# Local attention: the place of the score matmuls in TensorE's list

## The chip, the cores and the metric

The kernel runs on one core of a Trainium2 chip. The metric is the device time in microseconds (us) of one execution. A core has engines that each work through a list of their own in order: TensorE (PE in the rows, its weight loads PEld), VectorE (DVE), ScalarE (ACT), GpSimd (POOL) and SyncE (SP, which here only starts transfers). They meet only in semaphores: an instruction may wait until a counter has reached a value, and raises one when it is done. Whatever stands behind a waiting instruction in the same list waits too.

## The reference, cut to what matters

Four blocks follow one another, each added to the stream and normalised: full attention, a two-layer feed-forward block with local attention, a state-space block and a gated feed-forward block. The change touches the local attention of the second block, which runs twice (DEPTH is 2). The stream has 16 sequences of 256 positions and 128 channels. Each layer does:

```
h = shift_token(x)                     # half of the channels come from the position before
q, k, v = split(h @ wqkv)              # 8 heads of 64 channels
q = l2norm(q) * qs ; k = l2norm(k) * ksc
q, k = rotary_xpos(q, k)               # q * cos * scale + rotate_half(q) * sin * scale
sim = q @ k.T                          # windows of 64: own window and the one before
attn = softmax(where(mask, -inf, sim))
x = x + (attn @ v) @ wo
```

## The kernel before

Everything stays in the core's memory. The function `window_attention(l)` works on tiles of 128 positions, 32 of them (NT), two to a sequence; the tile T that opens a sequence (T even) has 128 keys for each query tile and the other one (T odd) has 192, because it also sees the window before. A tile is worked in two halves of four heads. So there are 64 steps, u = 2T + s with s 0 or 1, and a run in and a run out around them. In every step each engine runs through its own list of pieces, written out by hand in a function `step` for each engine. The helper `pair(lag, f)` runs piece f for the half that is lag steps back. The helper `prep(at, f)` runs f for a whole tile ahead of time: at 5 means in the tile's own first step, at 4 one step before, at 0 five steps before. Tiles 4 to 27 are a hardware loop over groups of four tiles; the rest is written out.

For one half the chain is: `scores` (TensorE, four score matmuls, line 997) - `move` (VectorE, line 913: adds the mask and takes the smallest value) - `exps` (ScalarE, line 836) - `invert` (VectorE, line 919, one step later) - `divide` (GpSimd, line 785) - `turn` (TensorE, line 1008, two steps after the scores) - the copies of the turned weights by VectorE (line 925) and ScalarE (line 843) - `weigh` (TensorE, line 1022, three steps after the scores: the weights times the values) - `out_copy` (ScalarE, line 849) - `out_project` (TensorE, line 1033) - `residual` (VectorE, line 932).

For a tile ahead the chain is: `turn_stream` (TensorE, line 961) - `shift` (VectorE, lines 875 and 876) - `project_qk` (TensorE, line 965, two of its three matmuls) - `squares` (ScalarE, line 806) - `lengths` (VectorE, line 881) - `roots` (ScalarE, lines 811 and 813) - `norm` (VectorE, line 889) - `cosines` (VectorE, line 896) and `sines` (GpSimd, line 775) - `rotate` (VectorE, line 904) - `turn_rotated` 0 for the queries and 1 for the keys (TensorE, line 984) - `queries` and `keys` (ScalarE, lines 822 and 827). `project_v` (the third matmul of line 965) makes the values of the tile, and `values` (ScalarE, line 818) copies them out.

The lists, by even step (s = 0) and odd step (s = 1); a number in brackets is how many steps or tiles away the work belongs:

- TensorE, even: scores, project_qk (T+2), project_v (T), turn (u-2), weigh (u-3). Odd: scores, turn_rotated 0 (T+1), turn (u-2), weigh (u-3), turn_rotated 1 (T+1), turn_stream (T+3), out_project (T-2).
- VectorE, even: invert (u-1), move (u), cosines 1 (T+1), rotate (T+1), copy of turned weights (u-2). Odd: lengths (T+2), invert (u-1), move (u), norm (T+2), cosines 0 (T+2), shift (T+3), residual (T-2), copy of turned weights (u-2), statistics.
- ScalarE, even: exps (u), squares (T+2), copy of turned weights (u-2), values (T), out_copy (u-3). Odd: stream copy (T+3), roots (T+2), queries (T+1), exps (u), copy of turned weights (u-2), out_copy (u-3), keys (T+1).
- GpSimd, even: divide (u-1). Odd: divide (u-1), sines (T+2).

Waits of TensorE that matter: `scores` waits for the keys of the tile (in an even step) and for the four moves of the half before, since its PSUM banks are used again. `turn_rotated` 0 waits for `rotate` of that tile and, because queries, keys and values pass through one PSUM bank (VBANK), for `values` of the tile before. `turn_stream` and `out_project` wait for `norm` (the YBANK order and the QBANK bank). `project_qk` waits for `shift` and for the `residual` of the odd step before.

Of the kernel before, what the change touches and what calls it, by code (L numbers as in the profile page):

```python
# [100 lines left out]
def build(nc, d, out):  # L101
# [18 lines left out]
    with ctx:  # L120
# [23 lines left out]
        def past(e, semaphore, value, alone=False):  # L144

            if not (isinstance(value, int) and value <= 0):
                (wait_alone if alone else lambda e, s, v: e.wait_ge(s, v))(e, semaphore, value)
# [546 lines left out]
        def window_attention(l):  # L694
            c = ExitStack()
            with c:
# [60 lines left out]
                with nc.Block() as block:  # L757
# [197 lines left out]
                    def _(e):  # L955
# [21 lines left out]
                        def turn_rotated(T, m, n):  # L977
                            e.wait_ge(S["r_ready"], T + 1)
                            if n == 0:
                                past(e, S["v_ready"], T)  # L980
                            else:
                                e.wait_ge(S["rT_ready"], 2 * T + 1)
                            for c4 in range(NC):
                                ins = e.transpose(ps[:, VBANK, c4 * P:(c4 + 1) * P],
                                                  RSN[:, m % 2, n * INNER + c4 * P:n * INNER + (c4 + 1) * P], ident[:, :])
                            ins.then_inc(S["rT_psum"], 1)
# [47 lines left out]
                                ins.then_inc(S["o_psum"], 1)  # L1034

                        def step(pair, prep):
                            pair(0, scores)
                            prep(1, project_qk)
                            prep(5, project_v)
                            prep(4, lambda T, m: turn_rotated(T, m, 0))  # L1040
                            pair(2, turn)
                            pair(3, weigh)
                            prep(4, lambda T, m: turn_rotated(T, m, 1))
                            prep(0, turn_stream)
                            pair(4, out_project)
                        run(e, step)

# [812 lines left out]
```

## Time and profile before

| | us |
|---|---|
| three runs, median (lowest, highest) | 1996.74 (1989.34, 1997.27) |
| the profiled execution | 2007.9 |
| its span, first to last instruction | 2006.1 |
| TensorE busy | 1625.5 (81%) |
| VectorE busy | 1572.5 (78%) |
| ScalarE busy | 1441.7 (72%) |
| GpSimd busy | 1165.9 (58%) |
| mean granted TensorE clock | 0.929 |

A timeline row gives the start of a run of like instructions in us from the span's start, its duration, the engine, line and operation, what it writes and reads, how many, and in brackets the idle time before it and who ended it.
### The profile page before, as it was taken

The numbers are of one execution on the slowest core, as the hardware profiler recorded it, in microseconds if no ns is written. First come the engines' busy times: TensorE is split into PE (matmuls) and PEld (weight loads), VectorE is DVE, ScalarE is ACT, GpSimd is POOL, SyncE is SP. The second block draws the span as 40 slices with busy tenths as digits, with TensorE's granted clock in tenths as the row PEclk, the third lists the DMA queues.
The fourth block names the chain that finished last, engine by engine and source line by source line (L and its number), as shares of the span: only waits on it lengthen the run. The fifth ranks groups of instructions, "written<-read, shape, count | busy, mean of one in ns | idle before, by whom it ended". The sixth has DMA issues, their size and how long they took to land. (4 is left out here: it accounts for less than half of the span.)

```text
span 2006.1 us, 45171 instructions
## 1 busy us (share of the span) xinstructions
PE 1625.5 (81%) x12300; PEld 1223.1 (61%) x12300; DVE 1572.5 (78%) x4356; ACT 1441.7 (72%) x4477; POOL 1165.9 (58%) x1700
## 2 busy tenths in 40 slices
PE   2888888894699999997899999894986777777576
PEld 2666666663366666675566666683675565565465
DVE  4887777777699999744899999466739999999744
ACT  2997788887477777643777777546858888888645
POOL 1665555565577777542677777521038888888501
PEclk9998898997799999988899999897969989989888
DMA  5100000000000000000000000000034444444001
GB/s 163 26 2 2 1 2 2 1 1 2 1 2 0 0 0 0 1 1 0 1 1 0 0 0 0 1 1 2 8 105 129 126 126 126 125 125 126 22 12 42
DMA packets 47319, 64.54 MB, mean 32 GB/s; under 512 B 8916, under 2 KB 21184, under 8 KB 47040
## 3 DMA queue, kind: packets, MB, share of 16 engines
q1 hardware_dynamic: 47168, 62.93, 11.2%
q14 instruction: 106, 0.87, 0.1%
q8 instruction: 45, 0.74, 0.1%
HBM read 60.29 MB, written 2.62 MB: 31 GB/s over the span
## 5 line engine op out<-in xcount | busy, mean ns | idle before, releaser
L785 POOL TENSOR_SCALAR w_probs<-w_probs,w_sum 128x192 f32<-128x192 f32 (+1 forms) x512 | 253.1, 515 | 183.5 <-DVE w_sum L919 182.3
L467 POOL TENSOR_SCALAR a_probs<-a_probs,a_sum 128x256 f32<-128x256 f32 x512 | 243.4, 497 | 175.3 <-DVE a_sum L569 175.2
L1500 POOL TENSOR_TENSOR Y<-m_b_rows,m_du 128x1024 f32<-128x1024 f32 x128 | 300.8, 2365 | 68.8 <-PE ps L1666 36.5
L836 ACT ACTIVATE w_probs<-w_scores,w_min 128x192 f32<-128x192 f32 (+1 forms) x512 | 212.1, 417 | 105.7 <-DVE w_min L913 104.8
L508 ACT ACTIVATE a_probs<-a_scores,a_min 128x256 f32<-128x256 f32 x512 | 253.7, 501 | 23.0 <-DVE a_min L563 22.9
L1544 ACT ACTIVATE ps<-m_dt,m_A 128x255 f32 (+1 forms) x512 | 217.4, 471 | 30.3 <-DVE Y L1592 30.0
L563 DVE CUSTOM_DVE_ANT_0 a_scores<-ps,a_dist 128x256 f32<-128x256 f32 x512 | 186.4, 420 | 62.2 <-PE ps L647 36.4
L775 POOL TENSOR_TENSOR w_rs<-w_qk,w_xpos 128x256 f32<-128x256 f32 x256 | 207.4, 840 | 33.0 <-DVE w_qk L889 30.4
L965 PE MATMUL ps<-w_qkv,w_hT 128*128 128x512 f32 x384 | 196.0, 647 | 3.9 <-DVE w_hT L876 3.9
L1666 PE MATMUL ps<-Y,ident 128*128 128x256 f32 x512 | 136.4, 413 | 55.1 <-DVE Y L1598 55.1
L1592 DVE TENSOR_TENSOR_SCAN Y<-ps,Y 128x1024 f32<-128x1024 f32 x64 | 145.8, 2279 | 19.9 <-ACT ps L1544 19.7
L658 PE MATMUL ps<-ident,a_probs 128*128 128x128 f32 x1024 | 151.1, 287 | 11.6 <-POOL a_probs L467 5.3
L1592 DVE TENSOR_TENSOR_SCAN ps<-ps,Y 128x1024 f32<-128x1024 f32 x64 | 145.9, 2279 | 2.6 <-ACT ps L1544 2.4
L1666 PEld LDWEIGHTS ps<-Y,ident 128*128 128x128 f32 x512 | 98.5, 203 | 78.1 <-DVE Y L1598 42.0
L913 DVE CUSTOM_DVE_ANT_0 w_scores<-ps,w_mask 128x192 f32<-128x192 f32 (+1 forms) x512 | 135.1, 320 | 14.1 <-issue 5.4
L658 PEld LDWEIGHTS ps<-ident,a_probs 128*128 128x128 f32 x1024 | 120.0, 147 | 29.7 <-POOL a_probs L467 8.8
L1558 ACT ACTIVATE m_weighed<-ps,m_c_turned 128x256 f32<-128x256 f32 x256 | 106.7, 467 | 31.5 <-issue 20.4
L965 PEld LDWEIGHTS ps<-w_qkv,w_hT 128*128 128x128 f32 x384 | 71.7, 201 | 81.2 <-issue 72.6
L997 PE MATMUL ps<-w_kT,w_qT 64*128 64x192 f32 (+1 forms) x1024 | 106.3, 326 | 12.5 <-ACT w_kT L827 11.1
L1646 PE MATMUL ps<-ident,Y 128*128 128x128 f32 x512 | 86.2, 293 | 35.0 <-ACT m_weighed L1558 18.8
L1022 PE MATMUL ps<-w_probsT,w_v 128*64 128x128 f32 x1536 | 112.1, 281 | 2.4 <-DVE w_probsT L925 2.4
L1008 PEld LDWEIGHTS ps<-ident,w_probs 128*128 128x128 f32 x768 | 89.5, 141 | 36.0 <-issue 29.7
(204 smaller groups left out, 4168.7 us busy)
## 6 DMA issues: line engine op xcount, KB each, us to landing
m_b_rows<-m_bc_rows SPq DMA_DIRECT2D x128, 256.0 KB, 4.3
m_c_rows<-m_bc_rows SPq DMA_DIRECT2D x64, 256.0 KB, 3.2
X<-in_x SPq DMA_DIRECT2D x4, 512.0 KB, 6.7
out_x<-X SPq DMA_DIRECT2D x8, 256.0 KB, 2.6
w_qkv<-in_wqkv SPq DMA_DIRECT2D x2, 768.0 KB, 4.5
a_copies_in<-in_copies SPq DMA_DIRECT2D x1, 1024.0 KB, 6.2
g_w<-in_w SPq DMA_DIRECT2D x2, 341.0 KB
a_rope<-in_rope SPq DMA_DIRECT2D x1, 512.0 KB, 3.9
```

The costliest lines, as they stand in the source:

```text
L467: e.tensor_scalar(pr, pr, SM[:, u, 4 * q + j:4 * q + j + 1], 1.0, ALU.mult, ALU.mult).then_inc(S["n_ready"], 1)
L508: e.activation(PR[:, q % 4, j, :], SBS[:, q % 2, j, :], ACT.Exp, scale=-1.0, bias=MN[:, u, 4 * q + j:4 * q + j + 1], accum_out=SM[:, u, 4 ...
L563: e.tensor_tensor_reduce(SBS[:, q % 2, j, :], ps[:, SBANK + j % 2, j // 2 * SEQ:(j // 2 + 1) * SEQ], dist[:, quads[q][1], :], 2.0 ** (-8.0 ...
L658: ins = e.transpose(ps[:, TBANK + half, at:at + P], PR[:, q % 4, j, kb * P:(kb + 1) * P], ident[:, :])
L775: e.tensor_tensor(dst[:, :, x, :], src[:, :, 1 - x, :], tab[:, x, :].unsqueeze(1).to_broadcast([P, FH, FD // 2]), ALU.mult)\
L785: e.tensor_scalar(pr, pr, SM[:, m, s, j:j + 1], 1.0, ALU.mult, ALU.mult).then_inc(S["n_ready"], 1)
L836: e.activation(PR[:, t, s, j, to:to + n], SBS[:, s, j, 0:n], ACT.Exp, scale=-1.0, bias=MN[:, m, s, j:j + 1], accum_out=SM[:, m, s, j:j + 1 ...
L965: return e.matmul(ps[:, QBANK + n, :], hT[:, m // 2, at:at + P], wqkv[:, n * INNER:(n + 1) * INNER], start=True, stop=True)
L1500: e.tensor_tensor(HB[:, k % NH, :, :, :], BB[:, k, :, :].unsqueeze(2).to_broadcast([P, PN, CH, SEQ]), DU[:, m, :, :].unsqueeze(1).to_broad ...
L1544: e.activation(decay(k)[:, at + 1:at + SEQ], DT[:, ch, bass.ds(i, 1), 1:SEQ].rearrange("p a s -> p (a s)"), ACT.Exp, scale=A[:, ch, n:n + ...
L1592: e.tensor_tensor_scan(h, decay(k), hb, 0.0, ALU.mult, ALU.add).then_inc(R["h_ready"], 1)
L1666: ins = e.matmul(ps[:, ABANK, ch * SEQ:(ch + 1) * SEQ], ident[:, :], HB[:, k % NH, n, ch, :], start=(k == VECTOR[0] and n == 0 and ch == 0 ...
```

## The change

In TensorE's list alone, `scores` moves from the front of the step to the place behind `weigh`. No instruction is added or taken away, and no wait is changed; the lists of the other engines are the same.

```diff
                         def step(pair, prep):
-                            pair(0, scores)
                             prep(1, project_qk)
                             prep(5, project_v)
                             prep(4, lambda T, m: turn_rotated(T, m, 0))
                             pair(2, turn)
                             pair(3, weigh)
+                            pair(0, scores)
                             prep(4, lambda T, m: turn_rotated(T, m, 1))
                             prep(0, turn_stream)
                             pair(4, out_project)
```

TensorE's list before, for the even tile just behind the hardware loop (T = 28), both steps. L997 are the scores (four matmuls), L965 the projections, L1008 turn, L1022 weigh, L984 turn_rotated (queries first, keys second), L961 turn_stream, L1033 out_project:

```order
L997 MATMUL ps<-w_kT,w_qT 128x128 x4
L965 MATMUL ps<-w_qkv,w_hT 128x512 x3
L1008 MATMUL ps<-ident,w_probs 128x128 x8
L1022 MATMUL ps<-w_probsT,w_v 64x128 x4
L997 MATMUL ps<-w_kT,w_qT 128x128 x4
L984 MATMUL ps<-ident,w_rs 128x128 x4
L1008 MATMUL ps<-ident,w_probs 128x128 x8
L1022 MATMUL ps<-w_probsT,w_v 64x128 x8
L984 MATMUL ps<-ident,w_rs 128x128 x4
L961 MATMUL ps<-ident,w_yg 128x128
L1033 MATMUL ps<-w_wo,w_oT 128x128 x4
```

The first L997 opens the even step, and the second one opens the odd step, with the projections, a turn and a weigh between them.

The same tile now, on the same engine:

```order
L965 MATMUL ps<-w_qkv,w_hT 128x512 x3
L1008 MATMUL ps<-ident,w_probs 128x128 x8
L1022 MATMUL ps<-w_probsT,w_v 64x128 x4
L997 MATMUL ps<-w_kT,w_qT 128x128 x4
L984 MATMUL ps<-ident,w_rs 128x128 x4
L1008 MATMUL ps<-ident,w_probs 128x128 x8
L1022 MATMUL ps<-w_probsT,w_v 64x128 x8
L997 MATMUL ps<-w_kT,w_qT 128x128 x4
L984 MATMUL ps<-ident,w_rs 128x128 x4
L961 MATMUL ps<-ident,w_yg 128x128
L1033 MATMUL ps<-w_wo,w_oT 128x128 x4
```

The scores of the even step now stand directly ahead of the turned queries (the first L984), behind the projections. The scores of the odd step stand behind its turn and weigh, with only the turned keys between them and turn_stream.

## Rows read from the trace of the kernel before

**Rows 1.** The page's engine line: busy time, share, instructions.

```profile
PE 1625.5 (81%) x12300; PEld 1223.1 (61%) x12300; DVE 1572.5 (78%) x4356; ACT 1441.7 (72%) x4477; POOL 1165.9 (58%) x1700
```

**Rows 2.** Windows: busy per engine (count), PEclk, DMA; steady part, layer one.

```profile
546.90:836.20 289.30, 276.79 (x2171) 194.37 (x2167) 268.65 (x888) 227.46 (x806) 207.98 (x346) 1.00 0.00 0
```

**Rows 3.** Timeline, TensorE, 620 to 640: start, us, line, tiles, passes, idle.

```profile
620.30 0.60 PE L1008 MATMUL ps<-ident,w_probs 128*128 128x128 f32 x4
...
626.90 0.71 PE L997 MATMUL ps<-w_kT,w_qT 64*128 64x128 f32 x8 [0.25 <-ACT w_kT L827]
627.54 2.84 PE L965 MATMUL ps<-w_qkv,w_hT 128*128 128x512 f32 x6
630.22 1.04 PE L1008 MATMUL ps<-ident,w_probs 128*128 128x128 f32 x8
631.19 0.66 PE L1022 MATMUL ps<-w_probsT,w_v 128*64 128x128 f32 x8
631.77 0.71 PE L997 MATMUL ps<-w_kT,w_qT 64*128 64x128 f32 x8
632.60 0.63 PE L984 MATMUL ps<-ident,w_rs 128*128 128x128 f32 x4
633.07 1.04 PE L1008 MATMUL ps<-ident,w_probs 128*128 128x128 f32 x8
634.03 1.09 PE L1022 MATMUL ps<-w_probsT,w_v 128*64 128x128 f32 x16
635.06 0.66 PE L984 MATMUL ps<-ident,w_rs 128*128 128x128 f32 x4
635.55 0.27 PE L961 MATMUL ps<-ident,w_yg 128*128 128x128 f32 x1
635.66 1.06 PE L1033 MATMUL ps<-w_wo,w_oT 128*128 128x128 f32 x8
636.77 0.92 PE L997 MATMUL ps<-w_kT,w_qT 64*128 64x192 f32 x8
```

**Rows 4.** Timeline, TensorE, 642 to 648.

```profile
646.89 0.71 PE L997 MATMUL ps<-w_kT,w_qT 64*128 64x128 f32 x8 [0.19 <-ACT w_kT L827]
```

**Rows 5.** Timeline, VectorE, 620 to 640.

```profile
627.79 0.29 DVE L913 CUSTOM_DVE_ANT_0 w_scores<-ps,w_mask 128x128 f32<-128x128 f32 x1
...
628.64 0.78 DVE L896 TENSOR_TENSOR w_rc<-w_qk,w_xpos 128x512 f32<-128x512 f32 x1
629.55 1.24 DVE L904 TENSOR_TENSOR w_rs<-w_rc,w_rs 128x1024 f32<-128x1024 f32 x1
630.86 0.69 DVE L925 COPY w_probsT<-ps 128x512 f32<-128x512 f32 x1
...
633.88 1.28 DVE L889 TENSOR_TENSOR w_qk<-ps,w_rn 128x512 f32<-128x512 f32 x2
...
636.87 0.29 DVE L932 TENSOR_TENSOR Y<-ps,Y 128x128 f32 x1 [0.40 <-PE ps L1033]
```

**Rows 6.** Timeline, ScalarE, 620 to 640.

```profile
628.13 0.40 ACT L836 ACTIVATE w_probs<-w_scores,w_min 128x128 f32<-128x128 f32 x1 [1.36 <-DVE w_min L913]
...
629.68 1.06 ACT L806 ACTIVATE w_sq<-ps 128x512 f32<-128x512 f32 x2
631.37 0.60 ACT L843 ACTIVATE w_probsT<-ps 128x512 f32<-128x512 f32 x1 [0.64 <-PE ps L1008]
631.87 0.59 ACT L818 ACTIVATE w_v<-ps 128x512 f32<-128x512 f32 x1
```

**Rows 7.** Timeline, all engines, fill of layer one.

```profile
524.97 0.81 PE L984 MATMUL ps<-ident,w_rs 128*128 128x128 f32 x4 [2.67 <-ACT w_qT L822]
...
527.63 5.05 PE L965 MATMUL ps<-w_qkv,w_hT 128*128 128x512 f32 x6
```

**Rows 8.** Windows around two pauses of TensorE.

```profile
222.00:239.00 17.00, 13.13 (x114) 9.26 (x111) 8.94 (x36) 10.21 (x35) 6.78 (x15) 0.70 0.01 3
520.00:535.00 15.00, 11.18 (x39) 5.40 (x38) 10.70 (x31) 7.78 (x24) 4.42 (x8) 0.71 0.00 0
```

## The prediction

> **What bounds the kernel now.** I read the page's engine line first [rows 1]: no engine is over 81% of the span, so the stage must be looked at by itself. The windows of the steady part of a layer [rows 2] show TensorE busy 276.79 of 289.3 us (96%) and VectorE 268.65 (93%), at the full clock (1.00). Then the timelines of the engines, one tile at a time. TensorE's scores of even steps start at 626.90, 636.77 and 646.89 [rows 3, 4]: two tiles take 19.99 us, 10.0 a tile, and in that time TensorE pauses little, by the rows only before the scores (0.25 and 0.19, ended by the copied keys). So the stage is bound by TensorE's own work with VectorE close behind it, and it works because each engine runs ahead of what the other still has to do: the scores at the front of a step are ready long before VectorE's list comes to its moves.
>
> **The change, part by part.** Nothing is removed and nothing added. What moves is when VectorE gets its scores, and what TensorE is to do behind them. The two lists must now be read as one loop. VectorE's even list is move, cosines, rotate; TensorE's item behind the even scores is the turn of the rotated queries, which waits for that rotate. Its item behind the odd scores is the turned keys, then turn_stream, which waits for norm, which in VectorE's list stands behind the move of the odd scores. So TensorE waits twice in each tile for something that VectorE begins only when TensorE has just handed over scores. Before, the projections, turn and weigh (even) and the queries' turn, turn and weigh (odd) stood between.
>
> I walk through an even tile; zero is the end of its even scores, and a hand-over from engine to engine is taken as 0.15 (TensorE's output matmuls end at 635.66 + 1.06 = 636.72, the residual starts at 636.87 [rows 3, 5]).
>
> VectorE: moves from 0.15, 0.85 long (627.79 to 628.64); from the start of cosines to the end of rotate 2.15 (628.64 to 629.55 + 1.24), so rotate is ready at 3.15 [rows 5].
> ScalarE: exps start 0.34 after the first move, at 0.49, and last 1.55 (628.13 to 629.68); squares 1.06; the copy of turned weights 0.50 until values starts; values 0.59 [rows 5, 6]. That ends at 4.1 to 4.2. Before, exps and values were also in this order, but values had its matmul early and nothing waited for it. Now the queries' turn needs it, because it writes the same bank. It is later than rotate, so it is the wait that ends last.
> TensorE: queries' turn at 4.2, then by starts 0.47, turn 0.96, weigh 1.03, odd scores 0.71 [rows 3]: 7.4. The copy of turned weights that turn needs ends at 0.15 + 0.85 + (630.86 + 0.69 - 628.64) = 3.9 on VectorE, in time. VectorE then has about 1.5 of lengths and inversion (631.55 to 633.88 less 0.85 of moves) and is free at 5.4, so it waits too.
> VectorE: moves at 7.5 to 8.4, norm 1.28 to 9.65 [rows 5].
> TensorE: turn_stream at 9.8, 0.11 later the output matmuls, 1.06, to 10.97 [rows 3]. Residual: 0.15 and 0.29 to 11.4 [rows 5]. project_qk, which waits for it, at 11.56. Before, the even scores stood in this gap. Three projections 2.68 by starts, to 14.24; then the next tile's short turn 0.53 (its duration of 0.60 less the 0.07 by which the next start comes early in the long one), weigh of eight 1.03, scores over 192 keys 0.92 [rows 3]: 16.7.
>
> For the odd tile: moves and exps are 0.25 longer, turn and weigh of the odd step 0.53 and 0.58 in place of 0.96 and 1.03, scores 0.92, and behind the projections 0.96, 0.58 and 0.71. That gives 16.35. The mean is 16.5 against 10.0: 6.5 us a tile. TensorE would be idle 6.9 of it: 4.2 behind the even scores, about 2 before turn_stream, 0.6 before the projections.
>
> GpSimd and the rest of ScalarE have slack in a tile of 16 us, as they had nearly enough in one of 10 (207.98 and 227.46 busy of 289.3 [rows 2]), so I cost them at nothing. The end of the wait for the keys before the scores (0.25 [rows 3]) is a gain of the same edit; it is inside the walk, since that wait no longer ends anything.
>
> There are 31 intervals between even scores in a layer. In the last one there is nothing left to norm, and in the first no turn or weigh; I count 30 full ones. 2 x 30 x 6.5 = 390 us.
>
> **The clock.** At the full clock that would be all. But the trace shows the granted clock fall when TensorE pauses. In the fill of this stage it paused 2.67 us before a turn, and over the 15 us around it was granted 0.71; around another, in the first attention, where it was idle 3.9 of 17 us, it was granted 0.70 [rows 7, 8]. At the lower level six projection passes took 5.05 us against 2.84 [rows 3, 7]. In the changed loop there is a pause of 4.2 and one of 2 in every tile, so I expect such a stretch always. TensorE's work on the chain is 0.47 + 0.96 + 1.03 + 0.71 + 1.17 + 2.68 + 0.53 + 1.03 + 0.92 = 9.5 in an even tile and 8.6 in an odd one, mean 9.05. At 0.71 it takes 12.7, 3.7 more. The bounds: none (the clock stays at 1.00) and 9.05 (always 0.50). I take the value of the two measured stretches. Sum: 60 x (6.5 + 3.7) = 612 us. On the profiled execution's own 2007.9 that is 2620; it lies 11 above the median of the runs, so on the median 1996.74 + 612 = 2609, about 2610.
>
> The Trainium skill, TensorE: Matmul & The Clock Gate, section "HAM oscillation — how this bites in real kernels", says that a loop of short bursts with waits between falls back to the lower clock again and again, so that each burst is run cold. By that rule the second rival below, 2930, is nearer than my value. The trace agrees that a pause costs the clock, but its 0.70 and 0.71 say that the clock came back within the stretch.
>
> **The rivals.**
> 1. The chain closes as I say, but the clock holds: 1996.74 + 390 = 2387. For it: in the steady part the clock is 1.00 in spite of the small pauses [rows 2]. Against it: a pause of 2.67 was enough [rows 7, 8], and 4.2 is longer.
> 2. The clock stays at 0.50 throughout: 60 x (6.5 + 9.05) = 933, so 2930. Against it: after both pauses TensorE came back to the full clock, and the projections, turn, weigh and scores are 5 us of work without a wait.
> 3. Only the first wait closes, the second is covered (norm is ready when the keys' turn ends, because VectorE gets ahead). Then a tile loses the 4.2 less the 0.25 it paused before, about 4: 60 x 4 = 240, so about 2240. Against it: norm stands behind the move in VectorE's list, and the odd scores end right before it.
> 4. Not slower. The scores' wait for the keys goes under the projections: 0.25 of idle before the scores [rows 3] in each of 62 tiles, 15 us, 1981. It decides the time if, when the even scores end, rotate and values have already run. For it: before, the queries' turn started 1.8 us after rotate had ended (630.79, 632.60 [rows 3, 5]). Against it: rotate stands behind the moves of those very scores, so it can't have run. I see only a misreading of the lists that would let this be.
>
> **How the numbers follow.** Forecast (2500 to 2730, a mean granted share of 0.62 to 0.83 of the stretch): 0.52. Rival 1 (2340 to 2500): 0.2. Rival 2 (over 2730): 0.14. Rival 3: 0.09. Rival 4: 0.03; the last 0.02 is no change for a reason I don't see. The range reaches from 2370, in rival 1, to 2780, which leaves out most of rivals 2 to 4. About 0.5% (10 us) is what a measurement of this kernel can tell from no change; faster by more than that 0.03, within it 0.02, slower 0.95.
>
> **What would show it.** In the profile after: the tile's period in the steady part 20 us (16.5 if only the clock is wrong); the queries' turn (L984) idle about 4 us before it, ended by the copied values (L818) rather than rotate (L904); turn_stream (L961) idle 1.5 to 2 us, ended by norm (L889); the projections (L965) idle about 0.5, ended by the residual (L932) or by shift; VectorE's moves (L913) idle before them in both steps, ended by the scores (L997); a granted clock near 0.7 where it was 1.00; the stages outside the two attentions unchanged. The prediction is wrong if the queries' turn finds rotate done, or if the period stays under 14 us.

## The result, and the profile after

The changed kernel takes 2591.95 us (median of four runs, 2589.17 to 2596.08); the kernel before, with one more run, 1994.49. The ratio is 1.2986, with a 95% interval from 1.2957 to 1.3016. The prediction said 2610 within 2370 to 2780. The profiled execution has a span of 2594.3 us, 588.2 longer.

The page after, its engine line and the granted clock in 40 slices, which answer to [rows 1]:

```profile
PE 1831.8 (71%) x12300; PEld 1358.7 (52%) x12300; DVE 1567.2 (60%) x4356; ACT 1438.1 (55%) x4477; POOL 1104.5 (43%) x1700
...
PEclk8999999777877878879678788877897889999978
```

The same row of the page before, where the steady part of the attention (slices 12 to 17 and 21 to 25) stands at 9; after, it lies in slices 9 to 18 and 21 to 28, all 7 or 8:

```profile
PEclk9998898997799999988899999897969989989888
```

The busy time of VectorE and ScalarE is what it was (1567.2 and 1438.1 us against 1572.5 and 1441.7), so neither does more work. TensorE has 206 us more busy time with the same 12300 instructions: it ran part of them at the lower clock. The rest of the 588 us is idle time.

The windows of 400 us in the first window attention (length, then busy time and count of TensorE, its weight loads, VectorE, ScalarE, GpSimd, then the granted clock), to be held against [rows 2]:

```profile
600.00:1000.00 400.00, 266.26 (x1521) 182.83 (x1522) 189.24 (x627) 157.94 (x563) 129.20 (x248) 0.79 0.00 0
```

A tile makes 75 passes on TensorE (16 for the scores, 6 for the projections, on average 12 and 24 for turn and weigh, 8 for the turned queries and keys, 1 for turn_stream, 8 for the output). So 1521 passes are 20.3 tiles: 19.7 us a tile, of which TensorE is busy 13.13 and idle 6.59. In [rows 2] 2171 passes are 28.9 tiles: 10.0 us, busy 9.56, idle 0.43. Of the 9.7 us more, 6.2 are idle time and 3.6 slower work (rounded). VectorE was 93% busy and is now at 47%.

TensorE's timeline after, one odd tile and the begin of an even one (start, duration, operation, and in brackets the idle time before it and who ended it), to be held against [rows 3]:

```profile
701.76 0.33 PE L961 MATMUL ps<-ident,w_yg 128*128 128x128 f32 x1 [1.81 <-DVE w_qk L889]
...
703.61 2.81 PE L965 MATMUL ps<-w_qkv,w_hT 128*128 128x512 f32 x6 [0.62 <-DVE Y L932]
706.26 0.60 PE L1008 MATMUL ps<-ident,w_probs 128*128 128x128 f32 x4
706.79 1.09 PE L1022 MATMUL ps<-w_probsT,w_v 128*64 128x128 f32 x16
707.81 0.92 PE L997 MATMUL ps<-w_kT,w_qT 64*128 64x192 f32 x8
713.06 1.09 PE L984 MATMUL ps<-ident,w_rs 128*128 128x128 f32 x4 [4.33 <-ACT w_v L818]
713.94 1.06 PE L1008 MATMUL ps<-ident,w_probs 128*128 128x128 f32 x4
714.93 1.12 PE L1022 MATMUL ps<-w_probsT,w_v 128*64 128x128 f32 x8
715.98 1.65 PE L997 MATMUL ps<-w_kT,w_qT 64*128 64x192 f32 x8
717.57 1.03 PE L984 MATMUL ps<-ident,w_rs 128*128 128x128 f32 x4
720.27 0.33 PE L961 MATMUL ps<-ident,w_yg 128*128 128x128 f32 x1 [1.68 <-DVE w_qk L889]
...
722.10 4.35 PE L965 MATMUL ps<-w_qkv,w_hT 128*128 128x512 f32 x6 [0.59 <-DVE Y L932]
```

There are three pauses in each tile: 4.33 us before the queries' turn, ended by the copied values (L818); 1.81 and 1.68 before turn_stream, ended by norm (L889); 0.62 and 0.59 before the projections, ended by the residual (L932). Between 600 and 1000 us they are all of TensorE's waits; the totals (us in all, times, longest) make 4.26, 1.82 and 0.56 on average:

```profile
PE ps L984 <- ACT w_v L818: 85.2, 20, 4.3
...
PE ps L961 <- DVE w_qk L889: 38.3, 21, 2.1
...
PE ps L965 <- DVE Y L932: 11.8, 21, 0.6
```

Between the pauses the clock shows: the scores over 192 keys took 0.92 at 707.81 and 1.65 at 715.98, six passes of projections 2.81 at 703.61 and 4.35 at 722.10. The granted clock (the third number from the end) in the first pause, in the work behind it and in the second pause:

```profile
708.75:713.00 4.25, 0.00 (x0) 0.00 (x0) 3.94 (x12) 3.66 (x13) 0.00 (x0) 0.83 0.00 0
713.10:718.50 5.40, 5.40 (x28) 4.08 (x28) 1.41 (x8) 1.52 (x6) 1.62 (x4) 0.51 0.00 0
718.70:720.20 1.50, 0.00 (x0) 0.00 (x0) 1.50 (x7) 1.50 (x8) 0.49 (x1) 1.00 0.00 0
```

The projections at 703.61 still ran at the full clock. The work behind the long pause ran at the lower one, and in the next pause, where it gains nothing, the clock was back at 1.00.

VectorE's and ScalarE's timelines at the first pause, to be held against [rows 5, 6]:

```profile
708.94 0.36 DVE L913 CUSTOM_DVE_ANT_0 w_scores<-ps,w_mask 128x192 f32<-128x192 f32 x1 [4.60 <-PE ps L997]
...
710.87 1.23 DVE L904 TENSOR_TENSOR w_rs<-w_rc,w_rs 128x1024 f32<-128x1024 f32 x1
...
717.82 0.36 DVE L913 CUSTOM_DVE_ANT_0 w_scores<-ps,w_mask 128x192 f32<-128x192 f32 x1 [3.95 <-PE ps L997]
...
712.33 0.59 ACT L818 ACTIVATE w_v<-ps 128x512 f32<-128x512 f32 x1
```

VectorE idles 4.60 us for the even scores and 3.95 for the odd ones. Rotate ends at 710.87 + 1.23 = 712.10, the copied values at 712.33 + 0.59 = 712.92; TensorE goes on at 713.06. The loss lies in the two attentions. Behind the first the next stage begins on TensorE at 1151.95 us after and at 853.51 before, 298.4 later; behind the second it begins at 1874.38 and 1284.73, 589.7 later. That is the whole of the 588 us by which the span grew, to within 2 us. (The medians of the runs lie 597 us apart; the profiled execution of the kernel before is 13 us over its median, that of the changed one 4.)

```profile
853.51 0.41 PE L1188 MATMUL ps<-STAT,g_shift 128*128 128x64 f32 x2 [1.09 <-PEq L757]
```

```profile
1151.95 0.41 PE L1188 MATMUL ps<-STAT,g_shift 128*128 128x64 f32 x2 [1.09 <-PEq L757]
```

### The profile page after: what moved, and what is told of

Read it like the earlier page. It is cut to its first block and busy times, and to the rows that moved or that the text cites. A ratio compares the mean times of both kernels' runs of the same rounds, so it can differ in the third digit from the quotient of the medians.

```text
span 2594.3 us, 45171 instructions
## 1 busy us (share of the span) xinstructions
PE 1831.8 (71%) x12300; PEld 1358.7 (52%) x12300; DVE 1567.2 (60%) x4356; ACT 1438.1 (55%) x4477; POOL 1104.5 (43%) x1700
## 5 line engine op out<-in xcount | busy, mean ns | idle before, releaser
L785 POOL TENSOR_SCALAR w_probs<-w_probs,w_sum 128x192 f32<-128x192 f32 (+1 forms) x512 | 194.2, 398 | 600.0 <-DVE w_sum L919 597.4
L984 PE MATMUL ps<-ident,w_rs 128*128 128x128 f32 x512 | 116.2, 369 | 267.8 <-ACT w_v L818 262.0
L965 PE MATMUL ps<-w_qkv,w_hT 128*128 128x512 f32 x384 | 260.4, 830 | 42.8 <-DVE Y L932 30.3
L984 PEld LDWEIGHTS ps<-ident,w_rs 128*128 128x128 f32 x512 | 76.2, 186 | 299.5 <-DVE w_rs L904 131.4
L965 PEld LDWEIGHTS ps<-w_qkv,w_hT 128*128 128x128 f32 x384 | 95.6, 268 | 154.5 <-issue 105.8
L658 PE MATMUL ps<-ident,a_probs 128*128 128x128 f32 x1024 | 150.0, 286 | 11.5 <-POOL a_probs L467 5.3
L1008 PEld LDWEIGHTS ps<-ident,w_probs 128*128 128x128 f32 x768 | 126.6, 183 | 49.7 <-issue 34.7
L1008 PE MATMUL ps<-ident,w_probs 128*128 128x128 f32 x768 | 146.4, 343 | 6.4 <-DVE w_probsT L925 5.2
L1022 PE MATMUL ps<-w_probsT,w_v 128*64 128x128 f32 x1536 | 142.8, 333 | 2.7 <-DVE w_probsT L925 2.4
```

Source lines behind the costliest of these rows:

```text
L658: ins = e.transpose(ps[:, TBANK + half, at:at + P], PR[:, q % 4, j, kb * P:(kb + 1) * P], ident[:, :])
L785: e.tensor_scalar(pr, pr, SM[:, m, s, j:j + 1], 1.0, ALU.mult, ALU.mult).then_inc(S["n_ready"], 1)
L965: return e.matmul(ps[:, QBANK + n, :], hT[:, m // 2, at:at + P], wqkv[:, n * INNER:(n + 1) * INNER], start=True, stop=True)
L1008: ins = e.transpose(ps[:, TBANK + half, at:at + P], PR[:, t, s, 2 * half + x, kb * P:(kb + 1) * P], ident[:, :])
```

## The experiments

The theory under test: TensorE and VectorE have become one loop, in which TensorE waits twice a tile for work that VectorE (and ScalarE) starts only with scores just handed over, and on top of that its pauses cost it clock. The rivals: every half pays for the later start of its own softmax chain; one pause alone makes the loss; the clock makes none of it. The runs came in three groups, each with its own runs of the kernel before (2004.54, 2008.49 and 2003.24 us), so ratios are compared; a ratio difference of 0.01 is 20 us.

**Only the even scores moved, only the odd ones moved.**

```diff
 def step(pair, prep):
-    pair(0, scores)
+    pair(0, lambda T, m, s: s == 1 and scores(T, m, s))     # the other run: s == 0
     ...
     pair(3, weigh)
+    pair(0, lambda T, m, s: s == 0 and scores(T, m, s))     # the other run: s == 1
```

> Only the scores of even steps stand behind weigh; those of odd steps are at the front again, so right behind the even ones. Loop theory (TensorE waits for what VectorE begins only after it has the scores): the queries' turn (L984) still waits about 4 us per tile, now split by the odd scores; behind the odd work there is only a short wait for norm (turn_stream, L961: under 1 us), because the odd moves start at about 6.3 instead of 7.5 us after the even scores. Walk: 14.4 us a tile at the full clock, 15.9 with a loss of clock: about 2350 us. Rival (the later scores lengthen each half's own softmax chain, and every half pays the same): half of the loss, 2290 us, with the waits on L1008 and L1022.

> Only the scores of odd steps stand behind weigh; those of even steps are at the front as before. Loop theory: the wait for rotate and for the copied values is gone (L984 waits under 1 us), the one for norm before turn_stream (L961) stays, about 2 us. Walk: 12.5 us a tile, 13.4 with some loss of clock: about 2200 us, so this part of the move costs about half of the even part. Rival (each half pays the same through its own softmax chain): 2290 us.

Measured: 2357.32 us, ratio 1.1763 (1.1724 to 1.1802), for the even part; 2202.33, 1.0973 (1.0907 to 1.1039), for the odd part. Both are where the loop theory had them, and equal shares are excluded: the even part costs 1.8 times the odd one. TensorE's timeline with the even scores moved:

```profile
712.77 0.72 PE L997 MATMUL ps<-w_kT,w_qT 64*128 64x128 f32 x8
714.68 0.71 PE L997 MATMUL ps<-w_kT,w_qT 64*128 64x128 f32 x8 [1.19 <-DVE w_min L913]
717.65 0.67 PE L984 MATMUL ps<-ident,w_rs 128*128 128x128 f32 x4 [2.26 <-ACT w_v L818]
```

With the odd scores moved:

```profile
710.43 0.63 PE L984 MATMUL ps<-ident,w_rs 128*128 128x128 f32 x4 [0.76 <-ACT w_v L818]
...
715.98 0.33 PE L961 MATMUL ps<-ident,w_yg 128*128 128x128 f32 x1 [1.78 <-DVE w_qk L889]
```

In the first the long pause is there, cut in two by the odd scores: 1.19, until the moves of the even scores have freed their bank, and 2.26, until the copied values. The short wait for norm before turn_stream that I expected shows up in 4 of 13 tiles (600 to 800 us), with at most 0.9. In the second the queries' turn waits 0.76 and turn_stream 1.78. So each part brings its own pause. The two ratios together exceed one by 0.2736, the whole change by 0.2986; they add nearly.

**Scores of both halves one place ahead of turn.**

```diff
     prep(4, lambda T, m: turn_rotated(T, m, 0))
+    pair(0, scores)
     pair(2, turn)
     pair(3, weigh)
-    pair(0, scores)
```

> The scores of both halves stand one place ahead of turn, so behind the projections in even steps and behind the queries' turn in odd ones. Loop theory: turn and weigh now lie between the even scores and the queries' turn and cover 1.6 us of the 4.2 us wait (L984 waits about 2.6), and turn and weigh cover the wait for norm nearly all (L961 under 0.7). Walk: 13.2 us a tile at the full clock, about 14.6 with a loss of clock: 2280 us. Rival (any place behind the front costs the same, since the chain of the half is late anyway): near 2590 us.

Measured: 2276.24 us, ratio 1.1365 (1.1321 to 1.141). The price goes with what stands between scores and the waiting item. The timeline:

```profile
706.17 0.71 PE L997 MATMUL ps<-w_kT,w_qT 64*128 64x128 f32 x8
706.82 1.09 PE L1008 MATMUL ps<-ident,w_probs 128*128 128x128 f32 x8
707.84 0.66 PE L1022 MATMUL ps<-w_probsT,w_v 128*64 128x128 f32 x8
711.05 0.66 PE L984 MATMUL ps<-ident,w_rs 128*128 128x128 f32 x4 [2.56 <-ACT w_v L818]
...
714.83 0.27 PE L961 MATMUL ps<-ident,w_yg 128*128 128x128 f32 x1
```

Turn and weigh run in the pause and leave 2.56 of it; behind the odd scores turn and weigh cover norm, and turn_stream has no wait at 714.83 (between 600 and 800 us it waits in 4 of 14 tiles, at most 0.9). The rival (any place behind the front costs the same) falls.

**The waits taken away one by one, in the changed kernel.** On ScalarE the copied values go to the front; on VectorE norm goes ahead of the odd moves; and both.

```diff
 # ScalarE
     prep(4, queries)
+    prep(5, values)
     pair(0, exps)
     prep(1, squares)
     pair(2, evac)
-    prep(5, values)
 # VectorE
     pair(1, invert)
+    prep(2, norm)
     pair(0, move)
-    prep(2, norm)
```

> The changed kernel, and in ScalarE's list the copy of the values stands ahead of exps, squares and the copy of turned weights, not behind. Loop theory: the queries' turn (L984) then waits for rotate (L904) instead, which is ready 3.3 instead of 4.2 us after the even scores: 0.9 us a tile, 55 us, about 2535 us. If rotate and not the values were the wait that ends last (rival on the place), nothing changes: 2592 us. If only the even half's softmax chain counted, nothing changes either.

> The changed kernel, and in VectorE's odd list norm stands ahead of the moves of the odd scores. Loop theory: norm no longer waits for the odd scores, turn_stream's wait (L961) goes from 1.75 us to near 0, and the next wait in line is the residual or the shift; 1.4 us a tile at the full clock, 0.5 more by the clock: 110 us, about 2480 us. Rival (the second pause is covered elsewhere, or the odd moves are then what is late): under 30 us gained, 2565 or more.

> The changed kernel with both: values ahead of exps on ScalarE, norm ahead of the odd moves on VectorE. Loop theory: the two gains lie one behind the other in the same loop and add: 0.9 + 1.4 us a tile and some clock, about 2420 us. Rival (they overlap, one wait hides the other): no better than the better of the two.

Measured: values first 2564.89 us, ratio 1.2746 (1.2702 to 1.2789); norm first 2457.66, 1.2204 (1.2153 to 1.2255); both 2384.5, 1.1872 (1.1845 to 1.19). Against 1.2986 the gains are 0.024, 0.078 and 0.111, or 48, 156 and 222 us. The first two make 0.102 together, and both edits gave 0.111, so they add, nearly: the two waits lie one behind the other in one loop, as said. The forecast sizes were 55, 110 and 170 us: norm's was too small, the measured gain is 1.4 times the forecast one. Windows of 400 us with values first:

```profile
600.00:1000.00 400.00, 280.06 (x1564) 187.75 (x1563) 196.47 (x651) 166.50 (x587) 130.75 (x251) 0.78 0.00 0
```

With norm first:

```profile
600.00:1000.00 400.00, 272.00 (x1770) 199.22 (x1770) 219.42 (x729) 184.28 (x657) 136.79 (x284) 0.82 0.00 0
```

And who waited how long in the same windows (total, times, longest), with values first and then with norm first:

```profile
PE ps L984 <- DVE w_rs L904: 69.2, 21, 3.4
```

```profile
PE ps L984 <- ACT w_v L818: 102.3, 24, 4.3
...
PE ps L965 <- DVE Y L932: 28.5, 23, 1.4
```

With values first the queries' turn waits for rotate (L904), at most 3.4 instead of 4.3 us. 1564 passes are 20.9 tiles of 19.2 us, idle 5.75 (0.85 less) but busy 13.4 (0.3 more): the shorter pause gave idle time back, and the clock (0.78) took part of it. With norm first no wait for norm is left among these, and the residual's wait has grown to at most 1.4. 1770 passes are 23.6 tiles of 16.95 us, idle 5.4 (1.2 less), busy 11.5 (1.6 less), clock 0.82. The pause itself went as walked; that its going returned more by the clock than by the pause is what I had undersized.

**The pauses filled.** Matmuls on the identity, whose result nobody reads, in the free columns of a score bank, and so only after the moves of that half have read it.

```diff
+def filler(even, n, wait=True):
+    def f(T, m, s):
+        if s == (0 if even else 1):
+            if wait:
+                e.wait_ge(S["s_moved"], 4 * (2 * T + s) + 4)
+            for _ in range(n):
+                e.matmul(ps[:, SBANK + 1, 384:512], ident[:, :], ident[:, :], start=True, stop=True)
+    return f
     ...
     pair(0, scores)
+    pair(0, filler(True, 20))              # the second run: 12
     prep(4, lambda T, m: turn_rotated(T, m, 1))
+    pair(0, filler(False, 7))              # 4
     prep(0, turn_stream)
     pair(4, out_project)
+    pair(0, filler(False, 3, False))       # 2
```

> The changed kernel with matmuls added whose results nobody reads: in every tile 20 behind the even scores and 7 behind the odd step's turned keys, both only after the moves of that half, and 3 behind the output matmuls. They fill TensorE's pauses and are meant to end before the pauses do. If the clock is worth 3.7 us a tile as the prediction had it, the granted clock is 1.00 in the stage and the time about 2390 us. If the pauses alone make the loss (clock worth nothing), it stays at 2590 or rises by what the added matmuls delay. If the filling is too long, the time lies between.

> As the filled kernel before it, with 12, 4 and 2 added matmuls in place of 20, 7 and 3. There 20 of them took 4.6 us and ran over the pause of 4.3; 12 take 2.75 behind a wait of 1.2 to 1.4, 4 take 0.9 in a pause of 2, 2 take 0.5 in one of 0.6, so none should end later than the pause did. If the clock is what the rest of the loss is, the granted clock stays at 1.00 and a tile takes the walked 16.5 us: 2390 us, 3.1 us a tile or 200 us under the changed kernel. If the pauses cost nothing by the clock, 2590.

Measured: with 20, 7 and 3, 2532.36 us, ratio 1.2646 (1.2594 to 1.2697); with 12, 4 and 2, 2408.84, 1.2037 (1.2001 to 1.2073). The first was too long to decide: its 20 matmuls ran 4.73 us after a wait of 1.17, longer than the pause they were to fill.

```profile
713.27 4.73 PE L1042 MATMUL ps<-ident 128*128 128x128 f32 x40 [1.17 <-DVE w_min L913]
717.84 0.60 PE L984 MATMUL ps<-ident,w_rs 128*128 128x128 f32 x4
```

The second fits. Its windows of 200 us, and its timeline around the first pause:

```profile
600.00:800.00 200.00, 173.03 (x1352) 132.36 (x1352) 112.28 (x372) 94.09 (x336) 76.12 (x148) 1.00 0.00 0
...
701.68 0.92 PE L997 MATMUL ps<-w_kT,w_qT 64*128 64x192 f32 x8
704.04 2.94 PE L1042 MATMUL ps<-ident 128*128 128x128 f32 x24 [1.44 <-DVE w_min L913]
706.91 0.63 PE L984 MATMUL ps<-ident,w_rs 128*128 128x128 f32 x4
```

The granted clock is 1.00. With the 36 added passes a tile makes 111, so 1352 passes are 12.2 tiles of 16.4 us, against the 16.5 of the walk. The queries' turn starts at 706.91, 4.31 us after the scores ahead of it end (701.68 + 0.92 = 702.60), as in the changed kernel (4.33): the pause is as long as it was, only filled, and what came back is the clock. (The copied values decide this start too: they end at 706.76.) It is worth 0.095 of the ratio, 190 us, or 3.3 us a tile (19.7 less 16.4). The pauses make the rest, 0.204.

**Two edits of the kernel before.** Norm ahead of the odd moves; and the even scores one place later, behind the projections of queries and keys, the odd ones in front.

```diff
 # VectorE, first run
     pair(1, invert)
+    prep(2, norm)
     pair(0, move)
-    prep(2, norm)
 # TensorE, second run
-    pair(0, scores)
+    pair(0, lambda T, m, s: s == 1 and scores(T, m, s))
     prep(1, project_qk)
+    pair(0, lambda T, m, s: s == 0 and scores(T, m, s))
```

> The kernel before with norm ahead of the odd moves in VectorE's list and nothing else. There TensorE waits 0.4 to 0.5 us a tile for norm before turn_stream. Loop theory for this kernel: that wait goes, but VectorE (93% busy) starts the odd exps 1.2 us later, and ScalarE's keys, which stand behind them and which the even scores wait for, end later: between 20 us faster (1975) and 60 slower, most likely 1 to 2% slower, 2020. Rival: the wait for norm is all that is left, 1970.

> The kernel before with the even scores one place later only, behind the two projections of queries and keys (1.8 us); the odd scores stay in front. The fourth rival of the prediction by itself: the wait of the even scores for the keys (0.2 us a tile) now lies under the projections, 12 to 15 us faster, 1982. Loop theory: project_v, turn and weigh (2.6 us), the odd scores and nothing else lie between the even scores and the queries' turn, which needs 4.2, so TensorE waits about 1 us there: 60 to 90 us slower, about 2075.

Measured: 2120.05 us, ratio 1.0598 (1.0571 to 1.0625), and 2125.28, 1.0626 (1.0597 to 1.0655). Both have the forecast sign, and both cost more than I said, by more than the stated ranges: 117 us where I expected between 20 faster and 60 slower, and 122 where I expected 60 to 90. TensorE with norm first:

```profile
697.77 0.92 PE L997 MATMUL ps<-w_kT,w_qT 64*128 64x192 f32 x8 [1.32 <-ACT w_kT L827]
...
705.81 0.27 PE L961 MATMUL ps<-ident,w_yg 128*128 128x128 f32 x1
...
708.93 0.71 PE L997 MATMUL ps<-w_kT,w_qT 64*128 64x128 f32 x8 [1.96 <-ACT w_kT L827]
709.58 4.50 PE L965 MATMUL ps<-w_qkv,w_hT 128*128 128x512 f32 x6
```

turn_stream has lost its wait, but the even scores now wait for the keys (L827), 1.96 us in this tile and 1.32 in the one before. Behind the pause of 1.96 the projections run 4.50 us; behind that of 1.32 they run 2.84. Between 600 and 800 us the granted clock is 0.93. The keys are copied behind the odd exps in ScalarE's list, and the exps now wait for moves that stand behind norm. I had walked no further than the exps; the walk should have gone on to the keys, and to the clock. TensorE with the even scores behind the projections:

```profile
705.35 0.92 PE L997 MATMUL ps<-w_kT,w_qT 64*128 64x192 f32 x8
...
708.71 0.92 PE L997 MATMUL ps<-w_kT,w_qT 64*128 64x192 f32 x8
710.57 0.63 PE L984 MATMUL ps<-ident,w_rs 128*128 128x128 f32 x4 [0.94 <-ACT w_v L818]
...
713.88 0.33 PE L961 MATMUL ps<-ident,w_yg 128*128 128x128 f32 x1 [0.90 <-DVE w_qk L889]
...
715.61 1.99 PE L965 MATMUL ps<-w_qkv,w_hT 128*128 128x512 f32 x4 [0.50 <-DVE Y L932]
```

The first row is the even scores, the second the odd ones. There are three waits: 0.94 for the values before the queries' turn, as expected, but also 0.90 for norm (in every second tile: 8 times in 17 tiles between 600 and 800 us) and 0.50 for the residual. The clock stays at 1.00 in that stretch, so this loss is nearly all pauses. I had priced the first wait and not followed the later VectorE list to the second and third. The saving that the fourth rival hoped for, under the projections, is lost in them.

No edit tried beats the kernel before.

## Why the prediction was right, and where not

- *TensorE waits twice for what VectorE begins with the scores.* Shown: both pauses stand in the trace of the changed kernel, and each comes and goes with its half of the move. One reading of the trace before was incomplete: TensorE paused not only before the scores. In every second tile turn_stream already waited about 0.5 us for norm (total, times, longest, 600 to 800 us), so the second wait was there in small:

```profile
PE ps L961 <- DVE w_qk L889: 4.7, 10, 0.5
```

- *The first pause is 4.2 us and ended by the copied values, not by rotate.* 4.33 and 4.24 us, ended by L818. With the values first the wait is rotate's and 0.9 us shorter in the longest case, as the walk had it (4.2 against 3.3).
- *About 2 before turn_stream, 0.6 before the projections.* 1.8 and 0.6 on average. The walk's own times give 1.7 for the first (9.8 less 7.4 and the keys' turn of 0.66); "about 2" was rounded up.
- *16.5 us a tile at the full clock.* 16.4 with the pauses filled.
- *The clock, 3.7 us a tile.* This is the mis-sized term: it is 3.3 by the filled kernel, 3.6 by TensorE's busy time. In the whole time the pauses cost 0.204 of the ratio, 407 us, where 390 were forecast, and the clock 190, where 222 were.
- *A granted share of 0.71.* This step failed. The trace shows 0.79, and 9.05 / 0.79 would have given only 2.4 more. The mean share counts the pauses, in which the clock costs nothing (0.83 and 1.00 in the two above, 0.51 in the work between), so it understates what the work loses: 9.56 us of work took 13.13, which is a share of 0.73. Too low a share and too mild a formula went against each other; that the term came out near is luck. The stretch behind the 0.71 was also not what it was read as, the effect of one pause of 2.67. In it the clock was 0.50 already ahead of that pause (518 to 521.5 us, behind waits of 4.06 and 0.81), rose to 1.00 in it (522.3 to 525) and fell to 0.55 behind it (525 to 527.6).
- *The range.* 2370 to 2780 holds rival 1's 2387 as well as the forecast, so the time being inside it does not tell the two apart. The granted clock of 0.79 and the filled kernel do.
- *60 full intervals.* The 589.7 us of the two layers over 9.73 a tile is 60.6, so the count was right to about 1%.
- *GpSimd at nothing.* Right: it was busy 43% of the span, and none of TensorE's waits in the stage was ended by it.
- The rule of the Trainium skill (TensorE: Matmul & The Clock Gate, "HAM oscillation — how this bites in real kernels") is that bursts between waits are run cold each time. The trace agrees in part: the work right behind the long pause was granted 0.51, but of the two sets of projections above one ran at full speed (2.81) and one did not (4.35), and the mean share was 0.79, not 0.50.
- *The rivals.* That the clock holds (2387) is, with the filled pauses, a kernel that was run: 2408.84 us. That only the first wait closes falls by the 1.7 us before turn_stream. Always half the clock falls by the 0.79. Not slower falls by the run with the even scores behind the projections, which tried the hoped-for gain alone and lost 6%.

What was missed in the runs behind it is of one kind: a wait priced alone. The norm-first runs and the late even scores all showed that the next wait in the loop, and the clock behind it, must be walked too.

## What to carry to other kernels

Where engines work through fixed lists, it is not enough to look at how much time lies between an item and its own users. Look at which item stands behind it in the producer's list, and whether the consumer starts that item's input only after the result just handed over. If so, the two lists run in turns. The distance between the hand-over and the waiting item, in us of other work, is the cover: here 4.2 was needed in even steps, and 0, 1.6 and 3.4 of it gave ratios of 1.30, 1.14 and 1.06, though in these the odd scores stood in different places. (The 3.4 runs from the end of the even scores, 705.35 + 0.92 = 706.27, to the begin of the wait, 710.57 less 0.94 = 709.63; the odd scores are part of it.) Walk one period by the durations of the old trace and close it on itself before you name a price; here that came within 1% of the period at the full clock.

## What the runs showed of the hardware

TensorE's clock made a third of the loss: 190 of 597 us, by filling the pauses with useless matmuls. A shorter first pause (3.4 in place of 4.3) brought no clock back (0.78 against 0.79), while taking away the second, of 1.8 us, raised it to 0.82 and cut TensorE's busy time by 1.6 us a tile, although the wait for the residual grew to at most 1.4. With pauses of 0.9 and 0.5 in every tile of 12 us and one more of 0.9 in every second the clock stayed at 1.00 (600 to 800 us). A single one of 1.96 was followed by projections at 4.50 instead of 2.84, one of 1.32 by projections at 2.84. In the changed kernel the clock was 0.51 in the work behind the long pause and 1.00 in the next pause; no run here shows what decides when it falls.
